# A Mamba block with a quantised feed-forward: features through a ring of four, B and C stored before the last weight loads, and the work ahead of the state scan in another order

## What was changed

- Features: the ring has four buffers (`RU = 4`) and the features of a tile are multiplied four tiles behind; the last two tiles (`UNSPLIT`), not only the last, are multiplied unsplit in float32. So two feature products stand inside the projection loop, where four stood, and six behind it.
- Gate pieces: one of tile 0 before the RMS product, the rest and one of tile 1 behind it; the others of tile 1 behind the dt products. The gate of tile 2 comes before the first turn of dt*u, that of tile 3 before the fourth arguments. ScalarE copies tiles 2 and 3 out together; VectorE copies 0 and 1.
- VectorE prepares the quantisation rows earlier in the convolution loop, and copies `dt_bias` before, not after, `hot_r`.
- Queue of SyncE: the store of B and C and the loads of `bb` and `cc` stand before the last two W_in loads.
- VectorE makes all tails first, then the turned dt*u; GpSimd makes the first gains of the own tokens later.
- TensorE does six products that nothing reads (`KEEP_BUSY`) before the first slot of the scan.

```diff
@@ -117,7 +117,8 @@
-    RU = 3
+    RU = 4
+    UNSPLIT = DT - 2
     RAW, RWX = 6, 3
@@ -132,7 +133,7 @@
     OUT_SLOTS = {GROUPS - 5: (0, 1), GROUPS - 4: (2, 3), GROUPS - 3: (4,), GROUPS - 2: (5,), GROUPS - 1: (6,)}
-    WARM_UP = 7
+    WARM_UP, KEEP_BUSY = 7, 6
     PAIRED = range(GROUPS - NG4, GROUPS - 1)
@@ -228,15 +228,18 @@
         c_hi, c_lo = at("offset_hi", [QROWS, P], F32R), at("offset_lo", [QROWS, P], F32R)
+        assert at.at <= scan_at + 16 * KB
+        hot_r = Region(nc, scan_at + 16 * KB, 16 * KB)("hot_r", [NGD, H + INTER], F32R)
         at = Region(nc, scan_at + 48 * KB, 24 * KB)
-        x_raw, xc = at("x_raw", [P, TB, H]), at("xc", [P, 2, L])
+        x_raw = at("x_raw", [P, TB, H])
+        xc = Region(nc, scan_at + 48 * KB, 8 * KB)("xc", [P, 2, L])
         u_hi, u_lo = at("u_hi", [P, RU, L], F32R), at("u_lo", [P, RU, L], F32R)
         at = Region(nc, scan_at + 88 * KB, 24 * KB)
         feat, square, normed = at("feat_raw", [P, L]), at("feat_square", [SF, L]), at("feat_normed", [SF, HIST])
         gmean, cw, cb = at("gmean", [SF, P]), at("cw", [P, DT, TAPS]), at("cb", [P, DT])
         bias_rows = at("bias_rows", [DT, P])
-        wxraw, wx_last = at("wxraw", [P, DT, SF]), at("wx_last", [P, P])
+        wxraw, wx_last = at("wxraw", [P, DT, SF]), at("wx_last", [P, DT - UNSPLIT, P])
         wx_hi, wx_lo = at("wx_hi", [P, DT, P], F32R), at("wx_lo", [P, DT, P], F32R)
@@ -276,11 +279,11 @@
         tp_b, rinv_p = bank[3], (bank[4][:, 0:HIST + 1], bank[5][:, 0:OWN - 1])
-        gate_p = [bank[3], bank[1], bank[6], bank[6], *[bank[7]] * 4]
+        gate_p = [bank[3], bank[1], bank[6], bank[6][:, OWN:], *[bank[7]] * 4]
         state = [pair[:, :] for pair in pairs[0:2]]
         args_p = pairs[2][:, :]
         tp_dtu = bank[7][:, P:P + HIST]
-        dtp = [None, *(bank[i] for i in (0, 1, 2, 6, 7, 0, 1))]
+        dtp = [None, *(bank[i] for i in (0, 2, 7, 6, 0, 2, 7))]
         dtp_first = (bank[7][:, 0:HIST + 1], bank[6][:, 0:OWN - 1])
@@ -495,23 +499,20 @@
                                  src[:, :].bitcast(F32)).then_inc(quant_out, 16)
-                for j in range(DT + RAW, 2 * DT):
-                    load_w(j)
-
-
-                sp.wait_ge(rows_made, HOT_ROWS)
-                sp.dma_start(hot_d, hot_r[:, :].bitcast(F32)).then_inc(quant_out, 16)
+                sp.wait_ge(hot_made, 1)
+                sp.dma_start(hot_d, hot_r[:, :].bitcast(F32)).then_inc(hot_out, 16)
                 sp.wait_ge(ts_done, 2)
                 sp.dma_start(bc_d, ts[R:SF, HIST:]).then_inc(bc_out, 16)
                 sp.wait_ge(bc_out, 16)
-                sp.wait_ge(quant_out, 16 * 6)
-                for dst, row, done in ((bb, 0, bb_in), (cc, NS, cc_in)):
+                for dst, row, done, free, count in ((bb, 0, bb_in, quant_out, 16 * 5), (cc, NS, cc_in, hot_out, 16)):
+                    sp.wait_ge(free, count)
                     for i in range(NS // NL):
                         sp.dma_start(dst[:, NL * i:NL * (i + 1), :],
                                      bc_d[row + NL * i:row + NL * (i + 1)].unsqueeze(0).broadcast_to(
                                          [P, NL, OWN])).then_inc(done[i], 16)
-                sp.wait_ge(gate_done, 1)
+                for j in range(DT + RAW, 2 * DT):
+                    load_w(j)
                 sp.dma_start(wo[:, :, :], w_out).then_inc(wo_in, 16)
@@ -591,10 +592,11 @@
-                    if m == DT - 1:
-                        pe.wait_ge(u_done, DT)
+                    if m >= UNSPLIT:
+                        pe.wait_ge(u_done, m + 1)
                         pe.wait_ge(wx_rest, 2)
-                        pe.matmul(fp, wx_last[:, :], u[:, m, :], start=False, stop=True).then_inc(wx_used, 1)
+                        pe.matmul(fp, wx_last[:, m - UNSPLIT, :], u[:, m, :], start=False,
+                                  stop=(m == DT - 1)).then_inc(wx_used, 1)
                         return
@@ -622,7 +624,7 @@
                     last.then_inc(ip_done, 1)
-                    if RU <= m < DT - 1:
+                    if RU <= m < UNSPLIT:
                         features(m - RU)
@@ -634,9 +636,7 @@
                         pe.wait_ge(soft_done, 4 + WHOLE)
-                    elif m == 3:
-                        pe.wait_ge(g_raw, 3)
-                    else:
+                    elif m > 3:
                         pe.wait_ge(tdtu_done, m - 1)
@@ -649,10 +649,8 @@
                         pe.wait_ge(feat_done, 1)
-                    elif d == 2:
-                        pe.wait_ge(g_raw, 2)
-                    elif d >= 4:
-                        pe.wait_ge(soft_done, {4: WHOLE, 5: FIRST, 6: 1 + WHOLE, 7: 2 + WHOLE}[d])
+                    elif d >= 3:
+                        pe.wait_ge(soft_done, {3: FIRST, 4: WHOLE, 5: 1 + WHOLE, 6: 2 + WHOLE, 7: 3 + WHOLE}[d])
                     r = ROW_GROUPS[(d + 1) % 3]
@@ -663,21 +661,20 @@
-                features(DT - 1 - RU)
-                features(DT - 3)
-                gate(0, range(KH // 2))
+                features(UNSPLIT - RU)
                 pe.wait_ge(late_in, 16 * 8)
                 pe.wait_ge(lo_done, KH)
                 pe.transpose(bias_p, bias_rows[:, :], ident[0:DT, 0:DT]).then_inc(bias_made, 1)
-                features(DT - 2)
-                features(DT - 1)
-                gate(0, range(KH // 2, KH))
+                for m in range(UNSPLIT - RU + 1, DT):
+                    features(m)
+                gate(0, range(1))
                 for i, c in enumerate(SPLIT):
                     pe.wait_ge(sq_done, i + 1)
                     if i == 1:
                         pe.wait_ge(bias_done, 1)
                     pe.matmul(rinv_p[i], gmean[:, :], square[:, c], start=True, stop=True).then_inc(ms_done, 1)
-                gate(1)
+                gate(0, range(1, KH))
+                gate(1, range(1))
                 first_dt_products()
@@ -688,12 +685,15 @@
                 dt_product(4)
+                gate(1, range(1, KH - 1))
+                dt_product(5)
+                gate(1, range(KH - 1, KH))
                 def turn_gain(d):
                     pe.wait_ge(dtuh_done, d + 1)
                     if d == 0:
-                        pe.wait_ge(soft_done, 5 + WHOLE)
+                        pe.wait_ge(soft_done, 7 + WHOLE)
                     else:
@@ -715,9 +715,10 @@
                         pe.wait_ge(b_placed, PADDED)
-                        pe.wait_ge(soft_done, 3 + WHOLE)
+                        pe.wait_ge(soft_done, 6 + WHOLE)
                     elif h == 2:
-                        pe.wait_ge(soft_done, 7 + WHOLE)
+                        pe.wait_ge(g_raw, 2)
+                        pe.wait_ge(soft_done, 5 + WHOLE)
                     elif h - 1 in POOLED:
@@ -798,22 +799,25 @@
-                dt_product(5)
+                dt_product(6)
                 arguments(0)
-                dt_product(6)
                 dt_product(7)
+                gate(2)
                 turn_gain(0)
                 arguments(1)
+                arguments(2)
                 turn_gain(1)
-                arguments(2)
-                gate(2)
+                gate(3)
                 arguments(3)
                 arguments(4)
                 contract(0, 0)
                 contract(0, 1)
                 turn_carry(0)
                 arguments(5)
-                gate(3)
+                pe.wait_ge(g_raw, LATE_GATES)
+                for _ in range(KEEP_BUSY):
+                    pe.matmul(bank[6][:, OWN:], ident[:, :], b_pad[:, 0, 0:OWN // BLK].rearrange("p n x -> p (n x)"),
+                              start=True, stop=True)
                 for s in range(1, GROUPS + 1):
@@ -1004,7 +1008,6 @@
                     act.activation(square[:, c], fp[0:SF, c], ACT.Square).then_inc(sq_done, 1)
-                gate_raw(0)
                 act.activation(feat[:, :], fp, ACT.Copy).then_inc(feat_done, 1)
@@ -1091,10 +1094,12 @@
                     exponentials(h)
-                gate_raw(2)
                 exponentials(3)
                 exponentials(4)
                 decays(0)
+                act.wait_ge(gate_done, LATE_GATES)
+                act.activation(g[:, 2:LATE_GATES, :].rearrange("p m t -> p (m t)"), bank[6],
+                               ACT.Copy).then_inc(g_raw, 2)
                 for s in range(GROUPS):
@@ -1108,7 +1113,6 @@
                     if s == 0:
-                        gate_raw(3)
                         skip_diagonal(0)
@@ -1212,37 +1216,39 @@
-                    if m == 4:
+                    if m == 1:
...
+                    if m == 5:
+                        dve.wait_ge(rows_made, SCALE_LO)
+                        dve.scalar_tensor_tensor(out=c_raw[:, :], in0=zr[:, :].bitcast(F32), scalar=-1.0,
+                                                 in1=sf[:, :], op0=ALU.mult, op1=ALU.mult).then_inc(rows_made, 1)
+                dve.wait_ge(bias_made, 1)
```

(64 more changed lines are left out.)

## The program it belongs to

```python
def ssm(hidden, W_in, conv_w, conv_b, W_x, W_dt, b_dt, A_log, D, W_out):
    x, gate = split(hidden @ W_in.T)                  # 1024 channels each
    x = silu(conv_b + sum_j conv_w[:, j] * shifted(x, j))      # causal, 4 taps
    ts, B, C = split(x @ W_x.T, [32, 16, 16])         # the "features"
    ts, B, C = rms(ts), rms(B), rms(C)
    dt = softplus(ts @ W_dt.T + b_dt)
    state = state * exp(dt * A) + dt * x * B          # step by step over the tokens
    y = sum_n(state * C) + x * D
    return (y * silu(gate)) @ W_out.T

def ffn(x, ...):
    w = scales[g_idx] * (nibbles(qweight) - (nibbles(qzeros)[g_idx] + 1))   # for gate/up and down
    h = silu(gate) * up
    return h @ w_down

x = x + ssm(layernorm(x)); x = x + ffn(layernorm(x))
```

## Where the time went without the edit

| | before |
|---|---|
| median of 3 runs | 281.21 us (279.83 to 281.98) |
| profiled execution | 281.11 us, span of its slowest core 279.3 us |
| spans of cores 0 to 7 | 277.0, 277.5, 276.4, 274.4, 276.5, 279.3, 279.2, 275.8 us |
| their mean granted TensorE clock | 0.988, 0.988, 0.994, 1.0, 0.988, 0.98, 0.98, 1.0 |
| busy: PE, DVE, ACT, POOL | 92%, 87%, 62%, 77% of the span |
| VectorE busy from 69 to 222 us, core 6 | 148.39 of 153 us |
| chain that ended last | PE 59%, DVE 24%, issue 7%, POOL 3%, ACT 3%, DMA 2% |

### Its profile

How to read it: one execution, slowest core, us unless ns; L and a number is a source line. 1 busy time by engine, 2 the same in 40 slices (tenths; PEclk the granted TensorE clock), 3 DMA queues, 4 the chain that set the end, 5 groups by cost and what they waited for, 6 DMA issues and landing times.

```text
span 279.3 us, 4766 instructions; the slowest of 8 cores (274.4 to 279.3 us)
## 1 busy us (share of the span) xinstructions
PE 258.3 (92%) x1632; PEld 182.1 (65%) x1632; DVE 242.6 (87%) x285; ACT 173.3 (62%) x368; POOL 216.0 (77%) x191
## 2 busy tenths in 40 slices
PE   6899997897799999999999798999999699999995
PEld 2478874444566666766666564656558599999993
DVE  3779777884999999999999999998989999899732
ACT  1498756958685866866778776886244454544430
POOL 2379959553999999999998998987153799979841
PEclk9999999959999999999999999999999799999999
DMA  5775521289900000000000000040055335543102
GB/s 129 223 150 197 153 66 56 61 235 312 348 5 0 2 0 1 2 0 2 1 2 1 0 4 0 2 150 23 20 147 155 114 110 164 155 121 92 32 0 75
DMA packets 12579, 23.12 MB, mean 83 GB/s; under 512 B 2666, under 2 KB 4122, under 8 KB 12428
## 3 DMA queue, kind: packets, MB, share of 16 engines
q1 hardware_dynamic: 12268, 22.30, 27.4%
q10 hardware_dynamic: 288, 0.52, 0.9%
HBM read 21.86 MB, written 0.96 MB: 82 GB/s over the span
## 4 chain that ended last, share of the span: by engine, by line
PE 59%; DVE 24%; issue 7%; POOL 3%; ACT 3%; DMA 2%; DVEq 0%; POOLq 0%; ACTq 0%
PE bank L764 10%; DVE bank L1282 10%; PE bank L51 8%; PE bank L52 8%; PE bank L53 8%; PE bank L727 6%; PE bank L774 5%; DVE prod L1292 3%; PE bank L643 3%; PE bank L741 3%; POOL gain L1503 3%; PE bank L798 2%; DMA x_raw<-x 2%; DVE e_hist L1270 2%; DVE tail_dt L1260 1%
## 5 line engine op out<-in xcount | busy, mean ns | idle before, releaser
L1503 POOL TENSOR_TENSOR gain<-u,bb 128x1024 f32<-128x1024 f32 x32 | 75.4, 2361 | 0.0
L1282 DVE TENSOR_TENSOR_SCAN bank<-bank,gain 128x1024 f32<-128x1024 f32 x32 | 73.2, 2288 | 0.4 <-POOL gain L1519 0.4
L764 PE MATMUL bank<-prod,ident 128*128 128x256 f32 x244 | 59.9, 387 | 0.0
L764 PEld LDWEIGHTS bank<-prod,ident 128*128 128x128 f32 x244 | 44.7, 190 | 13.0 <-issue 4.9
L1292 DVE TENSOR_TENSOR prod<-bank,cc 128x1024 f32<-128x1024 f32 x32 | 39.0, 1219 | 1.9
L727 PE MATMUL bank<-a_diag,tail_dt 32*128 32x512 f32 x128 | 36.7, 663 | 4.0 <-DVE e_hist L1270 3.6
L1062 ACT ACTIVATE bank<-late_dt,a_neg 128x255 f32<-128x255 f32 x96 | 39.9, 466 | 0.0
L1511 POOL TENSOR_TENSOR e_hist<-e_hist,dtu_t 128x1024 f32<-128x1024 f32 x13 | 32.6, 2507 | 3.4 <-ACT e_hist L1049 3.3
L1049 ACT ACTIVATE bank<-bank 128x1024 f32<-128x1024 f32 x19 | 19.0, 1010 | 14.9 <-PE bank L727 14.9
L1562 POOL TENSOR_TENSOR wg_lo<-q,wg_hi 128x512 fp32r<-128x512 f32 (+1 forms) x14 | 17.1, 1229 | 11.5 <-ACT wg_hi L1134 11.2
L1270 DVE TENSOR_TENSOR e_hist<-bank,dtu_t 128x1024 f32<-128x1024 f32 x19 | 22.8, 1212 | 3.3 <-ACT bank L1049 3.2
(11 more groups left out here) (203 smaller groups left out, 564.4 us busy)
## 6 DMA issues: line engine op xcount, KB each, us to landing
wraw<-w_in SPq DMA_DIRECT2D x16, 256.0 KB, 3.8
q<-qw_gu SPq DMA_DIRECT2D x12, 256.0 KB, 4.5
bb<-bc_scratch SPq DMA_DIRECT2D x4, 512.0 KB, 8.5
cc<-bc_scratch SPq DMA_DIRECT2D x4, 512.0 KB, 12.9
wo<-w_out SPq DMA_DIRECT2D x1, 2048.0 KB, 19.2
q_late<-qw_gu SPq DMA_DIRECT2D x8, 256.0 KB, 3.3
q_late<-qw_d SPq DMA_DIRECT2D x6, 256.0 KB, 3.5
q<-qw_d SPq DMA_DIRECT2D x4, 256.0 KB, 3.5
```

What stands on the lines that cost most here:

```text
L764: last = pe.matmul(yp, ident[:, :], prod[:, s % RP, n, :], start=False, stop=(g4 == NG4 - 1 and n == count - 1))
L1282: dve.tensor_tensor_scan(state[s % 2], state[s % 2], gain[:, s % RG].rearrange("p n t -> p (n t)"), 0.0, ALU.mult, ALU.add).then_inc(h_don ...
L1503: pool.tensor_tensor(gain[:, s % RG], dtu_o(d).unsqueeze(1).broadcast_to([P, 4, OWN]), bb[:, 4 * g4:4 * g4 + 4, :], ALU.mult).then_inc(dri ...
```

## On the chip

Faster: a run takes 1.4% less time than it did.

The change takes 278.28 us, the median of 4 runs, where the kernel before took 281.25 us: 3.0 us less. The ratio is 0.986, with a 95% interval of 0.981 to 0.990. On these chips a whole die at times runs at a lower clock; runs that it touched are left out of the ratio and of all that follows.

The account below looks back on a forecast made before the run. One chain through all engines was taken to set the first scan, then VectorE almost without a gap. 3.6 us of chain plus 2.2 us of clock, 5.8 us off 281.2, gave 275.4 us, between 272.5 and 279.3 us.

Parts of the forecast that it names:

- The clock term: Ahead of the first scan on the slowest core: about half of 4.5 us lost to half clock comes back, 2.2 us.
- harmless company of VectorE's first scan: At the first scan: the six idle TensorE products lie beside VectorE's work; no gain was counted for them.
- The shorter chain: From the projection loop to the start of dt: earlier features, RMS and dt products take off 3.6 us in sum.
- The last convolution tile: In the projection loop: with two feature products moved out, this tile starts about 1.4 us before 39.79 us.
- the unsplit product of tile 6: At the end of the features: no wait for tile 6's low half; the features end about 1.6 us sooner in all.
- the RMS: At the second RMS product: the 0.89 us wait for the bias copy and a 0.4 us ScalarE copy go.
- The 0.7 us for dt products freed of half a gate tile: Between RMS and dt: half of a 1.99 us gate tile stays, so dt products start about 0.7 us sooner.
- this gain would pass to the first scan: Between dt and the first scan: the 3.6 us off the start of dt were counted in full toward the end.
- From the first scan to the end one for one: From first scan to feed-forward: VectorE is busy almost without a gap, so the end follows the first scan one for one.
- The rival by which the idle products and the gate of tile 3 would delay the carry and push the half clock into the scan: First slots and scan: delays, later half clock and GpSimd's late gains lose 4 us, giving 283 us; slower had chance 0.04.

## Afterwards

### Why the prediction was right in direction and too large

The time went from 281.25 to 278.28 us; 275.4 us had been forecast, 5.8 us less, made of 3.6 us from a shorter chain and 2.2 us from the clock. Both terms were mis-sized, in opposite directions: 0.7 us of the chain and 3.2 us of the clock arrived at the first scan of the slowest cores. Their sum, 3.9 us, lies inside what the measured ratio of 0.981 to 0.990 allows; the medians differ by 3.0 us. That the two errors partly cancelled was luck.

**The main cause.** The gain is the half clock that no longer falls ahead of the first scan, 3.2 us on the two slowest cores of the kernel before. Before, some cores (2 of 8 in one profile, 4 of 8 in another) had TensorE at 1.2 GHz for 3.4 to 6.8 us from 56 to 58 us on, while it did the gate of tile 2 (3.8 us there, 2.0 at full clock) ahead of the exponentials' arguments. In the first of these profiles that made the way from the normalised features to the first scan 20.2 us, where undisturbed cores took 17.0. The metric is the slowest core, so such a core set the time. With the new order no core of the profile has it. With only the gates of tiles 2 and 3 moved and the six idle products added to the kernel before, none of 8 cores had it either, and the time was 280.1 us, beside 281.7 to 284.7 us for the kernel before. With the idle products alone taken out of the changed kernel, none of 8 cores had it ahead of the first scan; with the two gates put back as well, one of 8 had it again and lost 1.6 us by it up to the first scan.

What the earlier gates do there shows in TensorE's busy time: from 50 to 56.7 us it was busy 5.5 to 6.0 of 6.7 us on every core of the kernel before, and 6.6 us on every core with only gates and idle products changed. The whole change has 7.0 of 7 us from 48 to 55 us. The new order is no guarantee, though: with the pieces of gate tile 1 moved behind the dt products, TensorE was busy 5.65 of 7 us from 57 to 64 us, and 3 of 8 cores had half the clock from 64.4 to 65.0 us on; with these pieces left out, 1 of 8 had it from 63.2 us on.

**The clock term was right in kind, too small in size.** The prediction took the whole 4.5 us between the first scans of the slowest and the fastest core as the clock's and expected half of it, 2.2 us, back. The clock's part was 3.2 us, and all of it came back; the other 1.3 us stood between the two cores already at the normalised features (48.96 and 47.71 us), where both had the full clock. The Trainium skill says in "TensorE: Matmul & The Clock Gate", section "What's actually happening", that the throttled state is the default and that activity releases it. The traces agree: where TensorE was busy 4.0 of 7 us ahead, the next 7 us had 0.52 of the clock, and with 6.1 of 7 us they had 1.00.

**The idle products were taken for harmless company of VectorE's first scan, and do real work.** Without them all 8 cores fall to half the clock from 67 to 69 us on, and the mean core takes 278.0 us instead of 275.6. The kernel before had the gate of tile 3 in that place; with the gate put back there and no idle products, 1 of 8 cores had half the clock in that stretch.

**The shorter chain: 3.6 us forecast, 2.6 us measured up to the normalised features.** The last convolution tile starts 1.0 us sooner (1.4 forecast); the unsplit product of tile 6 gives 0.1 us (0.2 forecast); the RMS, without the wait for the bias copy and ScalarE's copy of the gate, 1.5 us (1.3 forecast). The 0.7 us for dt products freed of half a gate tile did not come, because the gate work there was not halved: three pieces of tile 0 and one of tile 1 make eight products, 1.99 us, as the whole gate tile before. In both kernels the first dt product starts as they end, 1.0 us behind the start of the first normalised features.

**The step that failed: that this gain would pass to the first scan.** Of 2.6 us only 0.7 arrived (65.5 to 64.9 us on undisturbed cores). The prediction followed the gate pieces ahead of the first dt product, and not where the other three pieces of tile 1 went: between the dt products of tiles 4, 5 and 6 (the description of the change says behind the dt products; they stand behind those of tiles 0 to 4 only). The first to the last softplus took 7.1 us for 4.9. The pieces take 1.13 and 0.70 us of TensorE, and the dt products, which ran together on different rows before, now wait behind them. With the pieces moved behind the dt products the stretch was 4.9 us again and the first scan came 0.8 us sooner after the features; with the pieces left out it came 1.6 us sooner. So 0.8 us was the price of the place, and about as much is work that has to stand somewhere. A gate piece uses all 128 rows of TensorE and a dt product 32. The Trainium skill has a rule for this in "TensorEngine Tiling (Array Packing)", section "Key Properties": changing the tiling mode drains TensorE. The trace agrees: the first weight load of a gate piece starts as the last dt product ends, 0.76 us after the load before it had ended, where two loads of one kind start 0.1 to 0.2 us apart. How much of the 2.2 us is this drain, no run separates.

**The rest of the account.** The softplus stretch costs 2.2 us and VectorE's turned copy between its first two weighted units 0.3; 0.6 come back, 0.5 of it between the last softplus and the first weighted unit. That is the 1.9 us.

**From the first scan to the end one for one: right.** First scan to last product with C takes 131.7 us before and 131.8 us after on cores without a lower clock in it, and the rest 78.4 and 78.3 us. One thing more moved the slowest core: core 6, the slowest of the changed kernel's profile, lost 2.3 us in one VectorE instruction (last section), without which it would have been among the fastest; the slowest would then have had 275.8 us. This is not the change's doing: the kernel before met the same on 2 of 8 cores when it was profiled once more. There it was followed by a second half clock, and the two cost 3.7 us behind the first scan, more than the 3.1 us that the slowest core, with 283.2 us, had lost ahead of it. So the scatter of the times is in part of this kind, and the share of the half clock ahead of the first scan in the times themselves, other than in the profiles, is not shown.

The rival by which the idle products and the gate of tile 3 would delay the carry and push the half clock into the scan, 283 us, did not come about. The clock stays at 1.00 there; without the idle products it does not.

### What to carry to other kernels

When a change takes work out of the critical chain, ask where the work was put: here pieces of a full-array product went between small row-tiled products, and 1.9 of the 2.6 us that had been won were gone at the first scan. On a metric that is the slowest of many cores, first look at what differs between the cores of one run; a stretch in which some of them have half the clock is worth more than a microsecond of order. In these runs TensorE had idle time ahead of every such stretch between 55 and 95 us, though not every core with that idle time fell, and where nearly all of it was filled none fell in the stretch right behind. Judge idle products by the clock of the stretch behind them, not by their own.

### What was not expected of the hardware

The half clock ahead of the first scan falls on some cores and not on others, and no row here tells beforehand on which: undisturbed and lagging cores have the same work and almost the same idle time ahead of it. Between 50 and 56.7 us of the kernel before, TensorE was busy 5.53 us on core 3 and 5.54 on core 5; only core 5 then ran at 0.50. Core 3, then core 5:

```profile
50.00:56.70 6.70, 5.53 (x28) 2.21 (x24) 6.61 (x13) 6.67 (x11) 2.73 (x3) 1.00 0.70 199
56.70:63.50 6.80, 6.29 (x82) 3.69 (x80) 6.62 (x8) 5.82 (x11) 5.81 (x6) 1.00 1.02 296
```

```profile
50.00:56.70 6.70, 5.54 (x32) 2.43 (x32) 6.00 (x13) 6.36 (x11) 2.84 (x4) 1.00 0.27 85
56.70:63.50 6.80, 6.80 (x18) 3.58 (x21) 5.30 (x7) 3.59 (x5) 4.67 (x6) 0.50 0.93 254
```

And one VectorE instruction took 3.48 us on core 6 of the change where it takes 1.21 us on the other seven; it started 0.05 us ahead of a GpSimd product of two tensors. Core 6, then core 3, where GpSimd's operation is the longer one:

```profile
80.65 3.48 DVE L1306 SCALAR_TENSOR_TENSOR g<-th,g 128x1024 f32<-128x1024 f32 x1
80.70 2.34 POOL L1522 TENSOR_TENSOR e_hist<-e_hist,dtu_t 128x1024 f32<-128x1024 f32 x1
```

```profile
81.36 1.21 DVE L1306 SCALAR_TENSOR_TENSOR g<-th,g 128x1024 f32<-128x1024 f32 x1
81.41 3.39 POOL L1522 TENSOR_TENSOR e_hist<-e_hist,dtu_t 128x1024 f32<-128x1024 f32 x1
```

3.48 us is 1.21 and 2.27, nearly the whole of the other's operation. The same instruction took 3.48 or 3.49 us on 5 of the 64 cores of the eight profiles: on core 6 here, on cores 1 and 4 when the kernel before was profiled once more, on core 0 of the change with the gates of tiles 2 and 3 put back and no idle products, and on core 0 of the change with three pieces of gate tile 1 left out. In four of these five cases the core was the slowest of its profile. It cost 2.0 to 2.3 us where the clock stayed full and 3.7 us in the three cases in which a half clock of 3.4 us followed 8 to 9 us later.

The Trainium skill's "SBUF — State Buffer", section "SBUF: two separate sides", says that a VectorE operation with two SBUF inputs and a GpSimd operation that reads SBUF exclude each other for a whole instruction, and that the one that starts first has the ports. The durations agree with the exclusion. That the first to start wins is not what the starts in the trace show: VectorE's is the first on both cores, by 0.05 us, and on core 6 it was the one that took longer. Why GpSimd's won there stays open; no run here tested this by itself.
